# Attention on one core: ScalarE copies one of the two banks that VectorE reduces

### What is the reference?

```python
x = x + _L0_attn_ref(_layernorm(x, axis=-1), ...)      # the layer of the change
x = x + _L0_ffn_ref(...)
x = x + _L1_attn_ref(...)
x = x + _L1_ffn_ref(...)

def _L0_attn_ref(x, ...):
    ...
    q = _layernorm(q, qn_scale, qn_bias)
    k = _layernorm(k, kn_scale, kn_bias)
    qg = q.reshape(b, g, hg, n, d)
    dots = jnp.einsum('bghqd,bgkd->bghqk', qg, k) * scale
    attn = jax.nn.softmax(dots, axis=-1)               # needs the maximum over 1024 keys
    out = jnp.einsum('bghqk,bgkd->bghqd', attn, v)
    ...
    return out @ Wout
```

### What does the change do?

In the first unit of a phase (an even unit, from phase 11 of each batch element on: 53 units for each, 106 in all) ScalarE copies the second head's bank to a free place in SBUF, one of two that alternate. VectorE takes the maximum of the first head's bank and then that of the copy. The second unit now waits for both the first maximum and the copy. ScalarE's logarithm of the sums is put ahead of the copy and the exponential that inverts them behind it. The second unit of each phase is as before.

```diff
@@ -230,6 +230,7 @@
         raw = wt[:, :]
         rawi = wt[:, W_GATE * P:].bitcast(I32)
         diagonal = rinv[:, 0:P]
+        aside_at = [xnt[:, 0, i * 512:(i + 1) * 512] for i in range(2)]
 
         x_in = [sem(f"x_in{b}") for b in range(BATCH)]
         wkv_in = sem("wkv_in")
@@ -285,6 +286,8 @@
         ql_made = sem("ql_made")
         scored = sem("scored")
         part_made = sem("part_made")
+        unit_kept = sem("unit_kept")
+        kept_read = sem("kept_read")
         max_made = sem("max_made")
         max_placed = [sem(f"max_placed{i}") for i in range(2)]
         key_scored = sem("key_scored")
@@ -367,6 +370,18 @@
 
         def place(m):
             return divmod(m, GROUPS)
+
+        FIRST_SPLIT = 2 * (LAG + 6)
+        SPLITS = 4 * SLOTS - FIRST_SPLIT // 2
+
+        def is_split(n, k):
+
+            return k % 2 == 0 and 8 * (n % SLOTS) + k >= FIRST_SPLIT
+
+        def split_count(n, k):
+
+            b, m = divmod(n, SLOTS)
+            return SPLITS * b + (8 * m + k - FIRST_SPLIT) // 2
 
         def queries(t, m):
             at, g = place(m)
@@ -668,6 +683,8 @@
                     pe.wait_ge(qh_made, TILES * b + 2 * at + 2)
                 if n or k:
                     pe.wait_ge(part_made, 8 * n + k)
+                if k % 2 and is_split(n, k - 1):
+                    pe.wait_ge(unit_kept, split_count(n, k - 1) + 1)
                 for h in range(2):
                     last = pe.matmul(scores[:, h * 512:(h + 1) * 512],
                                      qh[rows(h), PAIRS * g + hp, at * QB + t * P:at * QB + (t + 1) * P],
@@ -962,12 +979,27 @@
                     act.wait_ge(y_made, n)
                 act.activation(ot, outp, ACT.Copy).then_inc(out_kept, 1)
 
-            def invert(n):
+            def keep_unit(b, ph):
+
+                m, k = divmod(ph, 4)
+                n = SLOTS * b + m
+                if m >= SLOTS or not is_split(n, 2 * k):
+                    return
+                i = split_count(n, 2 * k)
+                act.wait_ge(scored, 8 * n + 2 * k + 1)
+                if i >= 2:
+                    act.wait_ge(kept_read, i - 1)
+                act.activation(aside_at[i % 2], scores[:, 512:1024], ACT.Copy).then_inc(unit_kept, 1)
+
+            def take_log(n):
 
                 act.wait_ge(sums_made, n + 1)
                 if n:
                     act.wait_ge(ot_made, n)
                 act.activation(rinv, sums_of(n), ACT.Ln).then_inc(log_made, 1)
+
+            def invert(n):
+
                 act.wait_ge(log_made, n + 1)
                 act.activation(rinv, rinv, ACT.Exp, scale=-1.0).then_inc(rinv_made, 1)
 
@@ -990,9 +1022,14 @@
                     if 0 <= m < SLOTS and k == 0 and SLOTS * b + m < LAST:
                         keep_out(SLOTS * b + m)
                     if b and ph == 4 * SLOTS + LAG + 1:
+                        take_log(LAST)
                         invert(LAST)
                         keep_out(LAST)
-                    if 0 <= m < SLOTS and k == 1 and SLOTS * b + m < LAST:
+                    inverts = 0 <= m < SLOTS and k == 1 and SLOTS * b + m < LAST
+                    if inverts:
+                        take_log(SLOTS * b + m)
+                    keep_unit(b, ph)
+                    if inverts:
                         invert(SLOTS * b + m)
                     if 0 <= ph - 4 * (SLOTS - 4) < TILES:
                         j = ph - 4 * (SLOTS - 4)
@@ -1076,6 +1113,7 @@
             square_keys(1, 1)
             keep_values(1, 1)
             guess_keys(1, 1)
+            take_log(SLOTS - 1)
             invert(SLOTS - 1)
             high_keys(1, 0)
             square_keys(1, 2)
@@ -1233,9 +1271,17 @@
                 pair, half = divmod(k, 2)
                 to = part[:, pair % 2, :, :]
                 dve.wait_ge(scored, 8 * n + k + 1)
-                dve.tensor_reduce(to[:, half, :], scores.rearrange("p (h k) -> p h k", h=2), AX_X, ALU.max, negate=True)\
-                   .then_inc(part_made, 1)
+                if is_split(n, k):
+                    i = split_count(n, k)
+                    dve.tensor_reduce(to[:, 0, 0:1], scores[:, 0:512], AX_X, ALU.max, negate=True).then_inc(part_made, 1)
+                    dve.wait_ge(unit_kept, i + 1)
+                    dve.tensor_reduce(to[:, 0, 1:2], aside_at[i % 2], AX_X, ALU.max, negate=True).then_inc(kept_read, 1)
+                else:
+                    dve.tensor_reduce(to[:, half, :], scores.rearrange("p (h k) -> p h k", h=2), AX_X, ALU.max, negate=True)\
+                       .then_inc(part_made, 1)
                 if half:
+                    if is_split(n, k - 1):
+                        dve.wait_ge(kept_read, split_count(n, k - 1) + 1)
                     if k == 1 and n >= 2:
                         dve.wait_ge(max_placed[n % 2], 16 * 8 * (n // 2))
                     if 4 * n + pair:
```

### What did one profiled run look like?

How to read it: one execution, slowest core, us unless ns; L and a number is a source line. 1 busy time by engine, 2 the same in 40 slices (tenths; PEclk the granted TensorE clock), 3 DMA queues, 4 the chain that set the end, 5 groups by cost and what they waited for, 6 DMA issues and landing times.

```text
span 838.9 us, 13787 instructions
## 1 busy us (share of the span) xinstructions
PE 810.6 (97%) x5002; PEld 464.7 (55%) x5002; DVE 630.8 (75%) x1041; ACT 473.1 (56%) x849; POOL 587.2 (70%) x385
## 2 busy tenths in 40 slices
PE   6998999999999999999899999999999999999998
PEld 5664454444445444467544444454444444887687
DVE  6997888777778777366877788777777777677773
ACT  3865555555555655768655555555565556654622
POOL 3766668878877887946558888678888877355840
PEclk9999999999999999999999999999999999999999
DMA  6000000000000000000000000000000002200001
GB/s 179 1 2 1 1 1 2 1 1 1 2 1 1 2 1 1 1 1 2 1 1 1 1 1 1 1 1 2 1 1 1 2 1 52 45 10 2 1 1 51
DMA packets 49741, 8.00 MB, mean 10 GB/s; under 512 B 42502, under 2 KB 48266, under 8 KB 49674
## 3 DMA queue, kind: packets, MB, share of 16 engines
q1 hardware_dynamic: 48810, 6.99, 5.3%
q10 hardware_dynamic: 864, 0.13, 0.1%
HBM read 5.92 MB, written 1.05 MB: 8 GB/s over the span
## 4 chain that ended last, share of the span: by engine, by line
PE 80%; DVE 11%; issue 3%; ACT 2%; POOL 2%; DMA 1%; SPq 1%; DVEq 0%; POOLq 0%; ACTq 0%
PE psum L707 26%; PE psum L692 19%; PE psum L672 12%; PE psum L722 4%; DVE part L1236 4%; PE psum L735 3%; PE psum L1811 2%; PE psum L560 2%; PE psum L1838 1%; PE psum L562 1%; PE psum L561 1%; PE psum L1868 1%; DVE space L1252 1%; PE psum L1800 1%; PE psum L653 1%
## 5 line engine op out<-in xcount | busy, mean ns | idle before, releaser
L529 POOL TENSOR_TENSOR space<-space 128x1024 f32<-128x1024 f32 x160 | 380.4, 2378 | 23.7 <-ACT space L956 5.6
L1236 DVE TENSOR_REDUCE part<-psum 128x2 f32<-128x1024 f32 x256 | 313.2, 1224 | 110.6 <-PE psum L672 107.8
L956 ACT ACTIVATE space<-psum 128x512 f32<-128x512 f32 x512 | 264.5, 602 | 144.8 <-PE psum L692 121.5
L707 PE MATMUL psum<-space,vb 128*64 128x512 f32 x1024 | 247.5, 605 | 2.1 <-ACT space L956 2.1
L534 POOL TENSOR_TENSOR space<-space 128x1024 f32<-128x1024 f32 x30 | 71.5, 2385 | 100.3 <-DVE space L1252 100.3
L672 PE MATMUL psum<-kh,qh 64*128 64x512 f32 x512 | 127.4, 494 | 5.8 <-DVE part L1236 4.7
L707 PEld LDWEIGHTS psum<-space,vb 128*64 128x64 f32 x1024 | 62.5, 136 | 108.2 <-issue 71.7
L672 PEld LDWEIGHTS psum<-kh,qh 64*128 64x128 f32 x512 | 47.6, 183 | 132.2 <-DVE part L1236 99.3
L692 PE MATMUL psum<-qh,kh 64*128 64x512 f32 x512 | 103.3, 396 | 0.0
L692 PE MATMUL psum<-ql,kh 64*128 64x512 f32 x512 | 102.0, 390 | 0.0
L692 PE MATMUL psum<-qh,kl 64*128 64x512 f32 x512 | 101.9, 390 | 0.0
(11 more groups left out here) (249 smaller groups left out, 1034.0 us busy)
## 6 DMA issues: line engine op xcount, KB each, us to landing
ql<-nmx SPq DMA_DIRECT2D x256, 0.5 KB, 2.0
wproj<-in_L_ffn_W SPq DMA_DIRECT2D x4, 256.0 KB, 2.9
out<-x SPq DMA_DIRECT2D x3, 256.0 KB, 2.1
x<-in_L_attn_x SPq DMA_DIRECT2D x2, 256.0 KB, 4.4
wproj<-in_L_attn_Wq SPq DMA_DIRECT2D x1, 512.0 KB, 6.6
x<-in_L_attn_x SPq DMA_DIRECT2D x1, 512.0 KB, 7.5
wout<-in_L_attn_Wout SPq DMA_DIRECT2D x1, 512.0 KB, 7.1
w1s<-in_L_ffn_W SPq DMA_DIRECT2D x2, 256.0 KB, 3.1
```

The source lines that it names most:

```text
L529: pool.tensor_tensor(to, pt[0] if u == 1 else to, pt[u], ALU.add)\
L707: last = pe.matmul(outp[rows(h), :], vb[:, place(m)[1], kt, :], pt[kt][:, h, :], start=(kt == 0), stop=(kt == TILES - 1))
L956: act.activation(pt[kt][:, h, :], key_scores[kt % 2][h], ACT.Exp).then_inc(exp_made, 1)
L1236: dve.tensor_reduce(to[:, half, :], scores.rearrange("p (h k) -> p h k", h=2), AX_X, ALU.max, negate=True)\
```

### How fast was the old version?

| | |
|---|---|
| median of 3 executions | 841.31 us (840.61 to 843.43) |
| profiled execution, first to last instruction | 838.9 us |
| TensorE matmul busy | 810.6 us, 97% |
| VectorE busy | 630.8 us, 75% |
| GpSimd busy | 587.2 us, 70% |
| ScalarE busy | 473.1 us, 56% |
| maximum of a unit, 128 x 1024, 256 times | 313.2 us, 1224 ns each |
| granted TensorE clock, mean | 0.998 |

### Faster or slower?

Faster: a run takes 1.6% less time than it did.

The changed kernel takes 828.66 us (827.11 to 829.02), the kernel before beside it 842.13 us. The ratio is 0.9837, with a 95% interval from 0.982 to 0.9853: between 12.4 and 15.2 us less, 13.5 us by the medians. The span of the profiled execution is 826.8 us, 12 us less than before.

A forecast was written before the change was run, and what follows sets the result against it. TensorE was taken to bound the attention stage. From 9.5 us of plain wait, or 20 us with the load hidden, it took 106 x 0.10, about 10.5 us, giving 831 us, with 820 to 842.5 holding it 8 times in 10.

The forecast's parts named there:

- TensorE bounds the stage and the wait is short: Attention stage, phases of about 4.1 us: TensorE sets the pace, and its second unit's wait for VectorE's maximum costs 0.09 us.
- The size per phase: Each of the 106 split phases was taken to gain 0.10 us, about 10.5 us in all.
- 0.09 us of plain waiting: Before the second unit: TensorE could begin at about 318.65 but loads at 318.74; 106 x 0.09 = 9.5 us.
- a weight load of 0.19 us that could run under the last key scores: Second unit's load, freed early: worth up to another 0.1 us a phase; with it hidden, 106 x 0.19 = 20 us.
- ScalarE's copy falls into idle time: In split first units, ScalarE's copy of one bank, about 0.52 us, fits its idle time before the exponentials.
- VectorE's extra 0.15 us is absorbed by 0.53 us of slack: VectorE pays about 0.15 us more a phase, but its second maximum ends 0.53 us before the next first unit.
- The strongest way to slower that was named: Late ScalarE copy puts VectorE over 0.53 us behind; each split phase loses 0.1 us, about 852 us; slower given 0.15.
- part of it back: Some of the 106 split phases would return part of the gain, so 0.10 us a phase was taken; no separate size.

### Why the prediction of 831 us came out right, and which of its steps missed

The main cause of the 13.5 us: TensorE makes two units of scores in a phase, into the same two PSUM banks, and its second unit had to wait until VectorE had reduced the first. Now ScalarE copies one bank while VectorE reduces the other, and both are free (312.77 us) before TensorE asks (313.03 us). That gives 0.19 us in each of 106 phases, 20 us. About 7 us of them go back, because in the shorter phases VectorE meets GpSimd's additions and is held up by them; 1.6 of the 7 us is a lower clock of TensorE behind one of the stalls. With GpSimd's fifth addition of each slot (four phases) cut short in both kernels, the difference between them was 841.39 - 820.37 = 21.0 us; with it in full, 13.5 us.

- **TensorE bounds the stage and the wait is short: right.** The plain phases fell from 4.11 to 3.93 us, no more, though the banks come free 0.5 us sooner. What TensorE does not ask for earlier is not gained.
- **The size per phase: 0.10 us was taken, 0.19 us came.** The prediction split the wait in two: 0.09 us of plain waiting, and up to 0.1 us of a weight load of 0.19 us that could run under the last key scores. It then took 0.10 us in the middle as an allowance. Both parts came in full: the second unit follows the last key scores 0.09 us sooner, and its load, which stood behind the wait, now starts 0.22 us before its matmul. With the maximum merely shortened to 432 of 512 keys, released about 0.17 us earlier, plain phases took 3.95 us, so 0.16 us of the 0.17 arrived, more than plain waiting has to give. The Trainium skill, "TensorE: Matmul & The Clock Gate", section "Step-by-step: what each phase is for", says that TensorE pulls weight loads ahead of matmuls under way when the row groups don't conflict or the load goes to the background weight buffer, but keeps the matmuls in order; this trace agrees (load at 313.03, under a key-score pair that began at 313.02).
- **ScalarE's copy falls into idle time: right.** It takes 0.60 us (estimated 0.52), starts beside VectorE's reduction at 312.07, and ends before the exponentials start. No wait for it shows in the trace. With no copy at all, and half of the maximum left out, the kernel took 828.06 us, no less than with it.
- **VectorE's extra 0.15 us is absorbed by 0.53 us of slack: wrong in one phase of four.** The cost was right (149 ns), and in three kinds of phase it was nearly all absorbed. The slack was read in a plain phase and taken for all. In the phases with the output projection VectorE also adds two tiles of exponentials (the tail addition), and that instruction went from 893 to 1224 ns in the mean. Those phases lost 2.1 us in all where 26 x 0.19 would have given 4.9: 4.6 us of the loss lie in two phases in the middle of the batch elements (15.5 us instead of the 10.9 that 5.61 and 5.64 less 0.19 each make), 2.5 us in the 24 others. In the two middle phases a small VectorE instruction on the variances was held up for nearly 2 us and TensorE stood still for 1.87 and 1.89 us. Behind the first of these stalls the granted clock fell to 0.50 (1.2 GHz instead of 2.4), which cost 1.6 of the 4.6 us: the values and the projection up to the next first unit took 4.33 us there and 2.74 us behind the second.
- **What held VectorE up was GpSimd; its own extra work only took the slack that would have hidden some of it.** With the addition of two tiles replaced by a one-input operation of the same width, none of them took over 0.69 us and the kernel took 822.19 us, with VectorE's other work unchanged. With the hold-up left in, but no copy and only half of the maximum to take, the 24 ordinary projection phases took 116.0 us instead of 117.9, where 115.4 would be without any delay. So in those phases the loss of 2.5 us needs both the hold-up and VectorE's own work. The two middle phases stayed long even so (6.62 and 8.62 us). The strongest way to slower that was named, a late copy behind which VectorE falls back, didn't occur; the loss came from GpSimd, which the change does not touch.
- **Why it starts with this change.** GpSimd has six additions of about 2.4 us in a slot, a fixed amount, and the slot went from about 18.2 to 17.5 us. In an undisturbed slot of the kernel before, GpSimd's fifth addition ends 1.25 us behind the first unit of the projection phase and VectorE's tail addition starts at 1.68 us. In the changed kernel with the one-input operation the fifth addition ends at 2.06 us and the operation starts at 1.78 us. So VectorE, timed by TensorE's phases, now comes before GpSimd's fifth addition has ended. Once the tail addition is late, GpSimd's next round starts late too (in one slot 5.95 us behind the first unit of the projection phase, against 4.67 us with the one-input operation), and the two meet again in the next slot. Before, such a delay died out: in four slots in a row the fifth addition ended 3.15, 2.37, 2.09 and 1.46 us behind the first unit. In the changed kernel it stays, at 3.55, 3.20, 3.22 and 3.17 us in the same slots. In the kernel before, cutting GpSimd's addition short gained nothing that can be told (841.39 against 842.36 us, ratio 0.9979 to 1.0005).

That the forecast number was near is luck, because the two misses went opposite ways: 9.5 us too little for the 106 phases together, and 7 us given back that the sum had only as a vague "part of it back".

Still open: how much of the 4.6 us of the two middle phases a different place for the small instruction on the variances would bring back; it wasn't tried. The one-input edit left them at 6.0 us, and the short GpSimd addition at 5.2 us. It is also open why the clock fell behind the stall of 1.87 us and not behind that of 1.89 us.

### What carries over to other kernels?

Price the release of a busy engine by when it would ask, not by how much sooner the buffer is free, and add the weight load that was stuck behind the wait. Then look for the engine that keeps its own pace, here GpSimd: when phases get shorter, its work lands elsewhere, so read the slack in every kind of phase, not in the plainest. An untouched instruction whose mean duration grows is the sign to look for. Where one phase is much longer than its like, read the granted clock in it before the whole length is put down to the wait.

### What did the runs show of the hardware?

A VectorE instruction can be held up by a GpSimd one, and the profile shows this as a longer duration of the VectorE instruction, not as idle time before it. A `tensor_tensor` with two inputs in SBUF, 0.68 us alone, took up to 2.3 us inside a batch element and 2.9 us at its end, and each of the 26 that took over 1 us ended 0.55 us after GpSimd's addition. A `tensor_scalar` on 128 x 8 values took 1.95 us and ended 0.02 us after GpSimd's block; with that addition cut short it took 0.17 us. The maximum of the copy in SBUF, one input, took 667 to 690 ns in all 106 cases, though GpSimd was busy for 71% of the span. The Trainium skill, "SBUF — State Buffer", section "Who interferes with whom", says that a VectorE instruction with two SBUF inputs contends with a GpSimd instruction that reads SBUF, that `tensor_scalar` can contend as well when its operands allow a mode with two ports, and that `tensor_reduce` never does on trn2. The one-input run agrees, at 822.19 us against 828.66.

A stall of TensorE can cost more than its own length. Behind stalls of 1.83 to 1.87 us the granted clock fell to 0.50 in four middle phases, of the changed kernel and of the two with a shortened maximum, and the values and the output projection up to the next first unit then took 4.33 to 4.43 us instead of 2.74. Behind a stall of 1.89 us it stayed at 1.00, as it did behind one of 1.54 us with half of the maximum and those of 0.95 and 0.94 us with the one-input operation.
